# A quarter of the node rows' last dense stage in one block with the attention's normalisation, a quarter in half groups beside the combination

**Profile.** One profiled execution on the slowest core, in us unless ns is written; L12 is line 12 of the kernel. 1 busy time (PEld: TensorE's weight loads), 2 busy tenths in 40 slices (PEclk: granted clock), 3 DMA queues, 4 the chain that ended last, 5 costly groups with the idle time before them and its releaser, 6 DMA issues. The chain is left out here.

```text
span 2922.2 us, 61506 instructions
## 1 busy us (share of the span) xinstructions
PE 2287.9 (78%) x12592; PEld 1690.7 (58%) x12592; DVE 2067.2 (71%) x5247; ACT 1753.3 (60%) x6849; POOL 1700.4 (58%) x1751
## 2 busy tenths in 40 slices
PE   1588888888887575599960799997888868888886
PEld 1266666666665565465540577776666645565654
DVE  6699999999999688789988555553777743333333
ACT  0378888888887476655530466765777734434443
POOL 1266666666674777577731122224666637777776
PEclk9599999999999799799985799998999978888888
DMA  1067777777776677655530367775666632222221
GB/s 34 24 207 238 239 240 241 240 239 238 237 239 226 169 202 196 168 138 146 145 83 0 102 203 212 206 204 162 198 205 200 207 81 68 70 70 71 71 71 53
DMA packets 579218, 463.37 MB, mean 159 GB/s; under 512 B 103985, under 2 KB 469416, under 8 KB 579130
## 3 DMA queue, kind: packets, MB, share of 16 engines
q1 hardware_dynamic: 534792, 374.84, 41.9%
q0 software_dynamic: 43904, 87.26, 11.6%
q10 hardware_dynamic: 462, 0.60, 0.1%
HBM read 233.63 MB, written 231.21 MB: 159 GB/s over the span
## 5 line engine op out<-in xcount | busy, mean ns | idle before, releaser
L961 POOL DMA_INDIRECT dn_XS<-x,dn_ends x196 | 194.8, 994 | 236.5 <-PE dn_bank L1061 146.9
L839 POOL DMA_INDIRECT gi_XS<-tab,gi_src_now x196 | 207.0, 1056 | 102.2 <-issue 59.0
L821 POOL DMA_INDIRECT gc_XS<-tab,gc_src_now x196 | 202.4, 1033 | 102.1 <-PE gc_bank L758 60.7
L961 POOL DMA_INDIRECT dn_XD<-x,dn_ends x196 | 223.2, 1139 | 60.2 <-issue 60.2
L2048 POOL DMA_INDIRECT out<-gi_OUT,gi_now x196 | 209.9, 1071 | 59.7 <-issue 58.8
L1040 PE MATMUL dn_bank<-pair_mix,dn_YT 128*128 128x256 f32 x784 | 194.8, 391 | 49.5 <-DVE dn_YT L1142 49.1
L876 ACT ACTIVATE dn_sp_square<-dn_Y 128x128 f32<-128x128 f32 x784 | 230.0, 296 | 1.6 <-DVE dn_Y L1163 1.3
L821 POOL DMA_INDIRECT s_XS<-tab,s_src_now x196 | 190.9, 974 | 56.3 <-issue 45.1
L821 POOL DMA_INDIRECT ga_XS<-tab,ga_src_now x196 | 186.1, 950 | 63.8 <-issue 54.5
L856 DVE TENSOR_TENSOR_SCAN gi_AG<-same,gi_AG,gi_MS 128x512 f32<-128x512 f32 (+1 forms) x48 | 61.7, 1285 | 198.9 <-ACT gi_MS L2145 198.9
L1040 PEld LDWEIGHTS dn_bank<-pair_mix,dn_YT 128*128 128x128 f32 x784 | 141.4, 190 | 86.7 <-issue 40.8
(11 more groups left out here) (403 smaller groups left out, 7839.0 us busy)
## 6 DMA issues: line engine op xcount, KB each, us to landing
dn_X<-x SPq DMA_DIRECT2D x98, 256.0 KB
tab<-dn_X1R SPq DMA_DIRECT2D x98, 256.0 KB, 3.3
tab<-dn_H1R SPq DMA_DIRECT2D x98, 256.0 KB, 3.4
tab<-dn_X2R SPq DMA_DIRECT2D x98, 256.0 KB, 3.7
tab<-dn_X3R SPq DMA_DIRECT2D x98, 256.0 KB
x_own<-dn_XD SPq DMA_DIRECT2D x98, 128.0 KB
tab<-dn_HR SPq DMA_DIRECT2D x98, 128.0 KB
s_XD<-tab SPq DMA_DIRECT2D x49, 256.0 KB
```

What stands on the lines that cost most here:

```text
L821: pool.indirect_dma_start(self.bufs[b][:, j * T:(j + 1) * T], None, self.table, bass.IndirectOffsetOnAxis(ap=self.now[b][:, j:j + 1], axis ...
L839: pool.indirect_dma_start(self.bufs[b][:, j * T:(j + 1) * T], None, self.table, bass.IndirectOffsetOnAxis(ap=self.now[b][:, j:j + 1], axis ...
L961: pool.indirect_dma_start(buf[b][:, j * T:(j + 1) * T], None, x, bass.IndirectOffsetOnAxis(ap=ends[b][:, j, which:which + 1], axis=0)).the ...
```

**Starting point.**

| what | value |
|---|---|
| time, median of 3 | 2929.96 us (2925.14 to 2931.44) |
| the profiled execution | 2923.9 us, span 2922.2 us |
| busy share of the span | PE 78%, weight loads 58%, DVE 71%, ACT 60%, POOL 58% |
| mean DMA rate over the span | 159 GB/s |
| highest DMA rate in a slice of 73 us (first pass) | 241 GB/s |
| `attention` in the trace | from about 1503 to about 1635 us |
| `gat_combine` in the trace | from about 1635 to about 2012 us |

**Reference program.**

```python
edge_index = jnp.stack([src, dst])
x = _layernorm(x + _L0(x, ...))      # two SAGE convolutions
x = _layernorm(x + _L1(x, ...))      # attention over 3 relations, 4 heads
x = _layernorm(x + _L2(x, ...))      # normalised sum over edges, one dense product
x = _layernorm(x + _L3(x, ...))

# _L1, for each relation: softmax over the edges into one node
smax = jax.ops.segment_max(score, dst, num_segments=N)
ex = jnp.exp(score - smax[dst])
denom = jax.ops.segment_sum(ex, dst, num_segments=N)
alpha = ex / denom[dst]

# _L3
e = (edge_feat @ We1 + be1) @ We2 + be2
msg = jax.nn.relu(e + node_feat[src])
pooled = jax.ops.segment_sum(msg, dst, num_segments=node_feat.shape[0])
h = (1.0 + eps) * node_feat + pooled
h = jax.nn.relu(_bn(h @ Wm1 + bm1, g1, b1, m1, v1)) @ Wm2 + bm2
return _bn(h, g2, b2, m2, v2)
```

**Patch.**

`attention` becomes one block that also hosts a tail over the first 25 groups of 512 rows (nodes 0 to 12,799). This tail, `TailInPsum`, leaves DVE out: the row is added in PSUM by four more matmuls of the turned row with the identity, ACT sums the squares and scales the rows out of PSUM, and POOL forms the inverse root of four values per row with a power. Its steps are unrolled, 28 of them, and the pieces of the normalisation that PE, ACT and POOL do (turned scores, scans, exponentials, the small matmuls and their evictions) stand as duties at fixed places between the tail's stages. The tail in `gat_combine` keeps its 49 steps but takes 256 rows in each (12,544 nodes). The tail in `gcn` takes the remaining 24,656 rows, still in 49 groups of 512. The buffer `at_own` goes into the space of the scores.

```diff
--- before.py
+++ after.py
@@ -33,6 +33,7 @@
 LN_EPS = 1e-5
 BN_EPS = 1e-3
 SLOTS = 224
+TAIL_FIRST, TAIL_SECOND = 25 * 512, 49 * 256
 def steps(eng, groups, lag, body):
@@ -1240,7 +1241,7 @@
 class Tail:
-    def __init__(self, kit, k, ctx, name, banks, first, end, n):
+    def __init__(self, kit, k, ctx, name, banks, first, end, n, add_in_sbuf=True):
         self.kit, self.k, self.nc, self.n = kit, k, kit.nc, n
         self.first, self.end = first, end
         self.rows = n * T
@@ -1250,7 +1251,8 @@
         def pair(what):
             return [kit.sb(f"{name}_{what}{b}", [T, C], F32, ctx) for b in range(2)]
-        self.X, self.XT, self.MA, self.MB, self.Y, self.OUT = (pair(w) for w in "X XT MA MB Y OUT".split())
+        self.X, self.XT, self.MA, self.MB, self.OUT = (pair(w) for w in "X XT MA MB OUT".split())
+        self.Y = pair("Y") if add_in_sbuf else None
         self.t_bank, self.a_bank, self.b_bank, self.o_bank = (bank[:, 0:C] for bank in banks)
         self.norm = Spread(kit, ctx, f"{name}_sp", n)
         self.x_in, self.stored = ([kit.sem(f"{name}_{w}{b}") for b in range(2)] for w in ("x_in", "stored"))
@@ -1376,6 +1378,97 @@
     def rstd(self, b):
         return self.norm.rstd[b][:, :].rearrange("p (j a) -> p j a", a=1).to_broadcast([T, self.n, D])
+
+
+class TailInPsum(Tail):
+
+
+    def __init__(self, kit, k, ctx, name, banks, first, end):
+        super().__init__(kit, k, ctx, name, banks[0:4], first, end, G, add_in_sbuf=False)
+        self.o_banks = banks[3:5]
+        self.mean, self.var, self.inv = ([kit.sb(f"{name}_{w}{b}", [T, G], F32, ctx) for b in range(2)]
+                                         for w in ("mean", "var", "inv"))
+        self.power = kit.sb(f"{name}_power", [T, G], F32, ctx)
+        self.summed, self.guarded, self.inverted, self.ready = (
+            kit.sem(f"{name}_{w}") for w in ("summed", "guarded", "inverted", "ready"))
+
+    def prepare(self, pool):
+        self.nc.gpsimd.memset(self.power[:, :], -0.5).then_inc(self.ready, 1)
+        pool.wait_ge(self.ready, 1)
+
+    def load(self, sp):
+        def stage(g, h, b):
+            need(sp, self.turned, g - 1)
+            sp.dma_start(self.X[b][:, :], self.at(self.k.tab[3], g)).then_inc(self.x_in[b], 16)
+        return stage
+
+    def project(self, pe):
+
+        def stage(g, h, b):
+            k, o = self.k, self.o_banks[b]
+            need(pe, self.x4, g - 1)
+            self.nc.tensor.matmul(o[:, :], k.ones[:, :], k.bn2_parts[:, :, :].rearrange("p j d -> p (j d)"),
+                                  start=True, stop=False)
+            pe.wait_ge(self.a, g + 1)
+            pe.wait_ge(self.b, g + 1)
+            for j in range(G):
+                at = slice(j * T, (j + 1) * T)
+                self.nc.tensor.matmul(o[:, at], self.XT[b][:, at], k.ident[:, :], start=False, stop=False)
+                self.nc.tensor.matmul(o[:, at], self.MA[b][:, at], k.wm2[:, 0, :], start=False, stop=False)
+                last = self.nc.tensor.matmul(o[:, at], self.MB[b][:, at], k.wm2[:, 1, :], start=False, stop=j == G - 1)
+            last.then_inc(self.out_mul, 1)
+        return stage
+
+    def copy_x(self, act):
+        def stage(g, h, b):
+            need(act, self.out_mul, g - 1)
+            act.wait_ge(self.turned, g + 1)
+            self.nc.scalar.activation(self.XT[b][:, :], self.t_bank, ACT.Copy).then_inc(self.xt, 1)
+        return stage
+
+    def spread(self, act):
+        def stage(g, h, b):
+            act.wait_ge(self.out_mul, g + 1)
+            need(act, self.inverted, g - 1)
+            for j in range(G):
+                last = self.nc.scalar.activation(self.norm.square[:, j * D:(j + 1) * D], self.o_banks[b][:, j * D:(j + 1) * D],
+                                                 ACT.Square, scale=D ** -0.5, accum_out=self.mean[b][:, j:j + 1])
+            last.then_inc(self.summed, 1)
+            act.wait_ge(self.summed, g + 1)
+        return stage
+
+    def invert_on_pool(self, pool):
+        def stage(g, h, b):
+            self.kit.hold("pool", pool, (self.summed, g + 1), (self.x4, g - 1))
+            self.nc.gpsimd.tensor_scalar(self.var[b][:, :], self.mean[b][:, :], LN_EPS, None, ALU.add
+                                         ).then_inc(self.guarded, 1)
+            self.kit.hold("pool", pool, (self.guarded, g + 1))
+            self.nc.gpsimd.tensor_tensor(self.inv[b][:, :], self.var[b][:, :], self.power[:, :], ALU.pow
+                                         ).then_inc(self.inverted, 1)
+        return stage
+
+    def scale_on_act(self, act):
+        def stage(g, h, b):
+            if not (isinstance(h, int) and h <= 0):
+                act.wait_ge(self.stored[b], h * 16)
+            act.wait_ge(self.inverted, g + 1)
+            for j in range(G):
+                at = slice(j * D, (j + 1) * D)
+                last = self.nc.scalar.activation(self.OUT[b][:, at], self.o_banks[b][:, at], ACT.Copy,
+                                                 scale=self.inv[b][:, j:j + 1])
+            last.then_inc(self.x4, 1)
+        return stage
+
+
+def hosted(tail, stages, duties):
+
+    for s in range(tail.groups + 3):
+        for place, (lag, stage) in enumerate(stages):
+            for duty in duties.get((s, place), ()):
+                duty()
+            g = s - lag
+            if 0 <= g < tail.groups:
+                stage(g, g // 2, g % 2)
 def two_streams(eng, n1, n2, lag, body):
@@ -1686,7 +1779,7 @@
                     (3, take), (2, subtract), (3, select([0, 1])), (1, flow_back), (3, select([2, 3]))]))
-def attention(kit, k, M):
+def attention(kit, k, M, out):
@@ -1702,15 +1795,62 @@
         by_tile = sb("at_by_tile", [T, M, CHUNKS, RH])
         score = sb("at_score", [Q, CH])
         work = sb("at_work", [Q, CH])
-        own = sb("at_own", [Q, CH])
+        own = k.scores[:, :, :].rearrange("p t n -> p (t n)")[0:Q, 0:CH]
         peak = sb("at_peak", [Q, CH])
         psum = [ctx.enter_context(nc.psum_tensor(f"at{i}", [T, 512], F32)) for i in range(8)]
         sc = Scans(kit, k, ctx, "ats", psum[7])
+        tail = TailInPsum(kit, k, ctx, "att", psum[2:7], 0, TAIL_FIRST)
+        spread_out = kit.sem("at_spread_out")
         chain, turned, took, act_in, act_out, factors, out_mul, out_took = Chain(kit, "at_chain"), *(
             kit.sem(f"at_{n}") for n in ("turned", "took", "act_in", "act_out", "factors", "out_mul", "out_took"))
         flowed, with_own = kit.sem("at_flowed"), kit.sem("at_with_own")
         with nc.Block() as block:
+            @block.sync
+            def _(sp):
+                hosted(tail, [(0, tail.load(sp)), (3, tail.store(sp, out))], {})
+                tail.finish(sp)
+
+            @block.gpsimd
+            def _(pool):
+                def add_own(*some):
+                    def duty():
+                        for n in some:
+                            at = slice(n * W, (n + 1) * W)
+                            pool.wait_ge(act_out, 1)
+                            pool.wait_ge(flowed, 1)
+                            nc.gpsimd.tensor_tensor(peak[:, at], peak[:, at], own[:, at], ALU.add).then_inc(with_own, 1)
+                    return duty
+
+                tail.prepare(pool)
+                hosted(tail, [(2, tail.invert_on_pool(pool))],
+                       {(16, 0): [add_own(0, 1)], (17, 0): [add_own(2, 3)], (18, 0): [add_own(4, 5)], (19, 0): [add_own(6)]})
+
+            @block.scalar
+            def _(act):
+                beta = k.beta[:, :, :].rearrange("p (c j) h -> p j c h", c=CHUNKS)
+
+                def exponentials():
+                    act.wait_ge(act_in, 1)
+                    nc.scalar.activation(own[:, :], peak[:, :], ACT.Exp, scale=-1.0).then_inc(act_out, 1)
+                    act.wait_ge(act_in, 2)
+                    nc.scalar.activation(score[:, :], score[:, :], ACT.Exp).then_inc(act_out, 1)
+
+                def take_beta(*some):
+                    def duty():
+                        for n in some:
+                            act.wait_ge(out_mul, n + 1)
+                            p = psum[n % 2][:, 0:4 * CHUNKS * H].rearrange("p (j c h) -> p j c h", j=4, h=H)
+                            for j in range(4):
+                                ins = nc.scalar.activation(beta[:, 4 * n + j, :, :], p[:, j, :, :], ACT.Copy)
+                            ins.then_inc(out_took, 1)
+                    return duty
+
+                hosted(tail, [(1, tail.copy_x(act)), (3, tail.scale_on_act(act)), (2, tail.spread(act)),
+                              (1, tail.relu(act, 0)), (1, tail.relu(act, 1))],
+                       {(9, 0): [exponentials], (17, 4): [take_beta(0)], (18, 1): [take_beta(1)], (18, 4): [take_beta(2)],
+                        (19, 1): [take_beta(3)], (20, 1): [take_beta(4)], (21, 1): [take_beta(5)], (22, 1): [take_beta(6)]})
+
             @block.vector
             def _(dve):
                 v, link = nc.vector, chain.on(dve)
@@ -1728,49 +1868,11 @@
```

(88 more changed lines are left out.)

**Estimate beforehand.** The prediction took PE to bound the combination and the host's steps the normalisation: 2930 us before, less 90 in the combination, plus 48 for the hosted normalisation, third layer unchanged, gave 2888 us, range 2862 to 2920.

**Effect.** About level: a run takes 0.33% less time than it did.

The changed kernel takes 2916.26 us (median, 2911.54 to 2917.82) against 2925.14 us before, measured beside it: a ratio of 0.9967, 95% interval 0.9953 to 0.9981. It is faster by about 9 us, or 0.3%, where 42 us were forecast. The profiled execution has a span of 2916.1 us against 2922.2 us, 6.1 us less.

The account below looks back on a forecast made before the run.

Parts of the forecast that it names:

- The combination is bound by PE, and half groups take half of the tail's PE work off: In the combination: PE busy 19.25 of 20 us; halving the tail's 4.1 us cuts a step from 7.59 to 5.75, giving 90 us.
- The two reasons given for not reaching 5.5 us: Combination step: remaining bytes would need some 238 GB/s, close to 241, and ACT's work leaves PE less slack; hence 5.75 us.
- The hosted step: Normalisation hosting 25 groups: projection 2.7 us, four squares, two ReLUs and semaphore latencies, about 5.9 us; 27 steps are 159 us.
- The time of the normalisation before: The attention's normalisation before the change was taken as 132 us, on a DVE chain with PE and ACT nearly idle.
- The waits at the duties: In the hosted block, turned scores, exponentials and small matmuls block the fixed order where they wait: about 21 us by estimate.
- hides beneath: In the hosted block, DVE's normalisation chain was said to be hidden beneath the host's steps, adding no time.
- The way to end slower: PE, ACT and DVE wait at fixed duties, 8 us a hosted step; combination 6.2 us a step by DMA; 2960 us, chance 0.10.
- the forecast's 180 us over 27 steps: The whole hosted normalisation: 159 us of steps plus about 21 us of duties, 48 us more than before.

**Why the prediction was right in direction and wrong in size.**

The forecast was 2888 us, 42 us faster, in a range of 2862 to 2920; measured were 2916.26 against 2925.14 us, 9 us faster. The time lies within the range and the direction is right, but the gain is a fifth of the forecast one. **The main cause of the measured outcome: the combination gave back 88 us, and the normalisation with 25 tail groups in it grew by 78 us, 30 us more than forecast. The largest single part of these 30 us, about 13, is that POOL's two tiny operations per hosted group wait out DVE's long instructions and stop ACT and PE: with these two operations left out the kernel took 2899.1 us, 17 us less.** No term of the forecast had that wait.

- **The combination is bound by PE, and half groups take half of the tail's PE work off: right.** The step was said to fall from 7.59 to 5.75 us, 90 us in all. It fell to 5.81 us; the phase shrank from 387.6 to 300.0 us, and with the half groups alone the kernel took 2837.4 us, 87.3 us less. The two reasons given for not reaching 5.5 us were room on DMA and ACT; the wait that the trace shows is that of PE for the tail's rows by DMA, 17.3 us in 31 steps at 224 to 226 GB/s (11.9 us in 29 steps before).

- **The hosted step: right.** It was said to be 5.9 us, set by projection, squares and ReLUs one behind the other. Undisturbed it is 5.72 us, and it is these three: 3.09 us until PE's projection releases the squares, 1.18 us of squares, 1.45 us of ReLUs. With the tail in a block of its own the 25 groups took 156.6 us with filling and draining, against 159 us forecast.

- **The time of the normalisation before: mis-sized by 10 us.** The forecast subtracted 132 us, read from stretches of 20 us and counting the end of the phase ahead of it and the landing of the next one's first loads. From its own first operation to the combination's first load it is 121.6 us. A block that replaces another has to be measured between the same two events in both; a third of the 33 us of missing gain is this alone.

- **The waits at the duties, 21 us forecast as one lump: mis-sized by about 6 us, the smaller part.** Duties are the pieces of the normalisation that stand at fixed places between the tail's stages on PE, ACT and POOL. With POOL's two operations left out the 24 hosted steps sum to 164.9 us, against 137.9 us for the tail alone, so that duties cost 27 us. The two exponentials with their table load make one step 11.76 us instead of 5.72, the turned scores one 9.73.

- **POOL: left out, 15 us in the steps and the step of the forecast that failed.** The forecast said that DVE's chain "hides beneath" the hosted tail, put nothing in the sum for what it does to POOL, and named PE, ACT and DVE as those that may wait for each other; POOL's own work, 1.3 us in a 5.7 us step, was no term either. DVE's chain did end before the tail, but it stopped it on the way. POOL's inverse root takes 1.04 us a group, but took 8.31 us where it began 0.14 us after the start of DVE's scan of 7.62 us, and it ended 0.83 us after that scan. ACT's scaling waits for the root (24.8 us in five waits), the squares and ReLUs stand behind the scaling in ACT's order, and PE stood for 5.9 us and was granted only 1.2 GHz in the 4 us that followed. The Trainium skill, "SBUF — State Buffer", section "Who interferes with whom", says that a VectorE instruction with two SBUF inputs contends with a GpSimd instruction that reads SBUF, that the ports the two share are an exclusive lock, and that the order of issue decides which of them blocks; these traces agree, for the scan (7.11 us for an operation of 0.23 us) as for the difference of two tiles (3.55 us).

- **Is it the blocking, or the extra hop over POOL?** The blocking. With DVE's long instructions cut into seven, taking POOL's two operations away saves 2.2 us of the steps; with them whole, 15.2 us. With the tail in a block of its own, where both operations stay and DVE is idle, every step but the first is 5.72 us. About 2.5 of the 15.2 us are of another kind: they lie in the two steps in which POOL has sums of the normalisation between its roots, and cutting DVE's instructions leaves them. Cutting alone is no full remedy: it brought 2909.8 us, 6.4 us less, because the pieces made each scan 9.1 us instead of 7.62 and each product 5.45 instead of 3.95, and PE, which had its scan duties at fixed places between the tail's stages, then stood at them: the step with one of them took 11.26 us instead of 7.10. With both edits at once the steps sum to 172.8 us, 7.9 us more than with POOL's two operations left out alone.

- **The way to end slower, 8 us a hosted step and 225 to 235 us in all: it did not come, but its step was near.** The steps averaged 7.50 us (180.1 / 24), where the forecast's 180 us over 27 steps are 6.7. The block took 199.6 us, the combination's step did not stay at 6.2 us, and the engines named for the waits were PE, ACT and DVE, without POOL. That the time still lies within the range is owed to the range's width: the term for the block alone was missed by 30 us.

- **The sum in the forecast's terms:** 2.4 us less for the tail alone, 6.8 more for duties and a slightly longer fill (199.6 - 156.6 - 15.2 - 21), 15.2 more for POOL, 10.4 for the size of the stage before, together the 30.0 us by which the block's cost was missed.

What stays open: the phases ahead of and behind the change differ by 3.6 us between the two profiled executions; no run here separates that from the spread of single executions (the seven times of the changed kernel span 6.3 us). How duties placed elsewhere would do was not tried, nor was the inverse root on another engine; the split of the 27 us over the duties is read from the traces and not tested.

**What to carry to other kernels.**

Before small operations go to POOL because it is idle, look at what DVE runs beside them: an operation of 0.2 us can take as long as the longest DVE instruction that reads two SBUF tiles, and if anything on the path stands behind it, price it at that length. Where two chains of different nature share fixed instruction orders, price their sum as the host's free step (here 5.72 us, right to 3%) plus every place where one waits for the other, one by one: here these were 43 us on 157, where 21 were forecast. And measure the stage that is to be replaced between the same two events in both kernels.

**What the runs showed of the hardware that was not expected.**

- A POOL operation on 128x4 took 0.23 us (a sum with a constant) and 1.04 us (a power), and up to 7.11 and 8.31 us behind a DVE scan. Beside a DVE reciprocal, which reads one tile, POOL's 84x512 sums kept their 1.25 us each.
- It goes both ways: a DVE product on 84x512 took 1.61 us instead of 0.69 where a POOL sum had begun 0.20 us ahead of it:

```profile
1647.45 2.93 POOL L1822 TENSOR_TENSOR at_peak<-at_peak,scores 84x512 f32<-84x512 f32 x2
...
1647.65 1.61 DVE L1889 TENSOR_TENSOR at_score<-at_score,at_peak 84x512 f32<-84x512 f32 x1
```

- Cut into seven linked pieces, a DVE scan over 3,584 columns cost 9.1 us instead of 7.62, some 0.2 us a piece.
